# Four graph layers and a Mamba block on one core: the depthwise convolution of chunks 1 to 5 on VectorE, and eight buffer pairs for GpSimd

### What is the reference?

```python
h = relu(adj @ x @ gcn_w + gcn_b)          # [4096, 128], then a layernorm with gain and bias
xz = h @ w_in                              # w_in: [128, 512]
xc, z = xz[:, :256], xz[:, 256:]
xpad = pad(xc, ((3, 0), (0, 0)))           # three rows of zeros ahead of the first
xconv = sum(xpad[k:k + L] * conv_w[:, k] for k in range(4)) + conv_b
u = silu(xconv)
dbc = u @ w_xp
dt = softplus(dbc[:, :8] @ w_dt + b_dt)
B, C = dbc[:, 8:24], dbc[:, 24:]
dA = exp(dt[:, :, None] * A[None])         # 16 states a channel
dBu = dt[:, :, None] * B[:, None, :] * u[:, :, None]
# scan over the 4096 rows: hst = dA * hst + dBu;  ys = hst @ C
y = (ys + u * D_skip) * silu(z)
return y @ w_out
```

### Which lines change?

The convolution of the first chunk and of the last two stays on TensorE. For chunks 1 to 5 TensorE makes only the plain projection of each half into PB, and VectorE makes the convolution from there: one pass with the last tap and the bias, then for each other tap a multiply-add over the columns that lie in the chunk and a tiny one over the first columns, whose inputs are the last three of the chunk before, kept in a new tile `past`. ScalarE's copy of the first half out of PB falls away, and its silu waits for VectorE. Before the first turn TensorE projects the last three columns of chunk 0 again, and VectorE copies them to `past`. Separately, dBu gets two more buffer pairs: six in the second chunk, eight from the third on. The new step functions are called in the turns that the last hunk lists.

```diff
@@ -1295,7 +1296,7 @@
             z2_pairs = [[cut(CH) for _ in range(NH)] for _ in range(4)]
             cwb = [z2_pairs[0][0], z2_pairs[0][1]]
             cw_all = z2f[:, at[0] - 8 * CH:at[0] - 6 * CH].rearrange("p (d k) -> p d k", k=K)
-            w_pairs = z2_pairs + [region(1)[2:4], region(1)[6:8]]
+            w_pairs = z2_pairs + [region(1)[i:i + 2] for i in (2, 6, 0, 4)]
             osb = qf[:, 0:CH]
             h_all = qf[:, CH:2 * CH + K - 1]
             hT = h_all[:, K - 1:]
@@ -1321,7 +1322,9 @@
 
             def pair(t):
 
-                return t % 4 if t < S else (t - S) % len(w_pairs)
+                if t < S:
+                    return t % 4
+                return (t - S) % 6 if t < 2 * S else t % 8
 
             def pair_before(t):
 
@@ -1351,6 +1354,14 @@
             def sp_bank(k, n, h):
 
                 return decay((k - 1) * S + n + 1, h)
+
+            def conv_on_pe(k):
+
+                return k == 0 or k > 5
+
+            def xz_before(k):
+
+                return sum(3 if conv_on_pe(j) else 2 for j in range(k))
 
             def steps(table, t):
 
@@ -1387,12 +1398,20 @@
                     if i == 0:
                         pe.wait_ge(m["hT_sb"], k + 1)
                     else:
-                        pe.wait_ge(m["xz_sb"], 3 * k + 1)
+                        pe.wait_ge(m["xz_sb"], xz_before(k) + 1)
                     nc.tensor.matmul(PB[:, :], win[:, DI + i * P:DI + (i + 1) * P], hT, start=True, stop=True)\
                         .then_inc(m["xz_ps"], 1)
                 elif step in ("x0", "x1"):
                     i = int(step[1])
-                    pe.wait_ge(m["xz_sb"], 3 * k + 2 + i)
+                    if conv_on_pe(k) or i == 0:
+                        pe.wait_ge(m["xz_sb"], xz_before(k) + 2 + i)
+                    else:
+                        pe.wait_ge(m["conv_rdy"], NH * (k - 1) + 1)
+                        pe.wait_ge(m["past_rdy"], NH * k + 1)
+                    if not conv_on_pe(k):
+                        nc.tensor.matmul(PB[:, :], win[:, i * P:(i + 1) * P], hT, start=True, stop=True)\
+                            .then_inc(m["xz_ps"], 1)
+                        return
                     for j in range(K):
                         last = nc.tensor.matmul(PB[:, :], wink[:, j, i * P:(i + 1) * P], h_all[:, j:j + CH],
                                                 start=(j == 0), stop=(j == K - 1))
@@ -1471,13 +1490,22 @@
                         act.wait_ge(m["o_ps"], 2)
                     nc.scalar.copy(o["zs"][i], PB[:, :]).then_inc(m["xz_sb"], 1)
                 elif step == "x0":
+                    if not conv_on_pe(k):
+                        return
                     act.wait_ge(m["xz_ps"], 4 * k + 3)
                     nc.scalar.activation(o["u"][0], PB[:, :], ACT.Identity, bias=cb[:, 0:1]).then_inc(m["xz_sb"], 1)
                 elif step == "silu":
-                    act.wait_ge(m["xz_sb"], 3 * k + 3)
-                    nc.scalar.activation(o["u"][0], o["u"][0], ACT.Silu).then_inc(m["u_rdy"], 1)
-                    act.wait_ge(m["xz_ps"], 4 * k + 4)
-                    nc.scalar.activation(o["u"][1], PB[:, :], ACT.Silu, bias=cb[:, 1:2]).then_inc(m["u_rdy"], 1)
+                    if conv_on_pe(k):
+                        act.wait_ge(m["xz_sb"], xz_before(k) + 3)
+                        nc.scalar.activation(o["u"][0], o["u"][0], ACT.Silu).then_inc(m["u_rdy"], 1)
+                        act.wait_ge(m["xz_ps"], 4 * k + 4)
+                        nc.scalar.activation(o["u"][1], PB[:, :], ACT.Silu, bias=cb[:, 1:2]).then_inc(m["u_rdy"], 1)
+                    else:
+                        act.wait_ge(m["xz_sb"], xz_before(k) + 2)
+                        for h in range(NH):
+                            act.wait_ge(m["conv_rdy"], NH * (k - 1) + h + 1)
+                            act.wait_ge(m["past_rdy"], NH * k + h + 1)
+                            nc.scalar.activation(o["u"][h], o["u"][h], ACT.Silu).then_inc(m["u_rdy"], 1)
                     nc.scalar.copy(h_all[:, 0:K - 1], h_all[:, CH:CH + K - 1]).then_inc(m["carried"], 1)
                     for h in range(NH):
                         nc.scalar.activation(o["zs"][h], o["zs"][h], ACT.Silu).then_inc(m["zs_rdy"], 1)
@@ -1500,6 +1528,8 @@
                         act.wait_ge(m["sp_exp"], NH * k + h + 1)
                         if k:
                             free(act, (k - 1) * S + SP_P + 1, h)
+                        else:
+                            act.wait_ge(m["past_rdy"], NH)
                         nc.scalar.activation(sp_bank(k, SP_P, h)[:, :], ev[h], ACT.Identity, bias=1.0)\
                             .then_inc(m["sp_p"], 1)
                 else:
@@ -1572,9 +1602,11 @@
                     pool.wait_ge(m["wk_rdy"], K)
                 pool.wait_ge(b_in[t % BUFS], 16 * (t // BUFS + 1))
                 before = pair_before(t)
-                if before is None and pair(t) >= 4:
+                if before is None and pair(t) in (4, 5):
                     pool.wait_ge(m["dA_rdy"], NH * S)
                     pool.wait_ge(m["dBu_rdy"], NH * S)
+                if before is None and pair(t) in (6, 7):
+                    pool.wait_ge(m["o_ps"], 1)
                 for h in range(NH):
                     if before is not None:
                         pool.wait_ge(m["summed"], summed(before) + h + 1)
@@ -1603,6 +1635,27 @@
                 if step == "stats":
                     dve.wait_ge(m["h_rdy"], k + 1)
                     bn_of(seq, hbuf, 0, mvs, m["hvar"])
+                elif step in ("conv0", "conv1"):
+                    if conv_on_pe(k):
+                        return
+                    h = int(step[4])
+                    cv = o["u"][h]
+                    dve.wait_ge(m["xz_ps"], 4 * k + 3 + h)
+                    if h == 0:
+                        dve.wait_ge(m["ax_ps"], k + 2)
+                        dve.wait_ge(m["past_rdy"], NH * k)
+                    seq(nc.vector.tensor_scalar(cv, PB[:, :], cw[:, h, K - 1:K], cb[:, h:h + 1], ALU.mult, ALU.add))
+                    for j in range(1, K):
+                        tap = cw[:, h, K - 1 - j:K - j]
+                        seq(nc.vector.scalar_tensor_tensor(out=cv[:, 0:j], in0=past[:, h, K - 1 - j:K - 1], scalar=tap,
+                                                           in1=cv[:, 0:j], op0=ALU.mult, op1=ALU.add))
+                        if j == K - 1:
+                            nc.vector.tensor_copy(past[:, h, :], PB[:, CH - K + 1:CH]).then_inc(m["past_rdy"], 1)
+                        ins = nc.vector.scalar_tensor_tensor(out=cv[:, j:], in0=PB[:, 0:CH - j], scalar=tap,
+                                                             in1=cv[:, j:], op0=ALU.mult, op1=ALU.add)
+                        if j < K - 1:
+                            seq(ins)
+                    ins.then_inc(m["conv_rdy"], 1)
                 elif step == "a":
                     for h in range(NH):
                         dve.wait_ge(m["sp_p"], NH * k + h + 1)
@@ -1712,6 +1765,11 @@
                     pe_prep(pe, 0, "hT")
                     pe_ax(pe, 1, 72, 96)
                     pe.wait_ge(m["wk_rdy"], K)
+                    pe.wait_ge(m["hT_sb"], 1)
+                    for h in range(NH):
+                        last = nc.tensor.matmul(decay(0, 0)[:, h * (K - 1):(h + 1) * (K - 1)], win[:, h * P:(h + 1) * P],
+                                                h_all[:, CH:CH + K - 1], start=(h == 0), stop=(h == NH - 1))
+                    last.then_inc(m["past_ps"], 1)
                     for i, step in enumerate(("z0", "z1", "x0", "x1", "dbc", "dt0", "dt1")):
                         pe_prep(pe, 0, step)
                         pe_ax(pe, 2, 12 * i, 12 * (i + 1))
@@ -1787,7 +1845,11 @@
                     for j in range(K):
                         nc.vector.tensor_tensor(wink[:, j, :], win[:, 0:DI], cw_all[:, :, j], ALU.mult)\
                             .then_inc(m["wk_rdy"], 1)
-                    for step in ("stats", "a", "bc"):
+                    dve_prep(dve, seq, 0, "stats")
+                    dve.wait_ge(m["past_ps"], 1)
+                    nc.vector.tensor_copy(past[:, :, :], decay(0, 0)[:, 0:NH * (K - 1)]
+                                          .rearrange("p (h j) -> p h j", h=NH)).then_inc(m["past_rdy"], NH)
+                    for step in ("a", "bc"):
                         dve_prep(dve, seq, 0, step)
                     for k, step in [s for t in range(-4, 0) for s in steps(DVE_STEPS, t)]:
                         dve_prep(dve, seq, k, step)
@@ -1810,7 +1872,7 @@
         PE_STEPS = [("h", -3), ("hT", 0), ("z0", 1), ("z1", 2), ("x0", 3), ("x1", 5), ("dbc", 8), ("dt0", 9), ("dt1", 10)]
         ACT_STEPS = [("h", -2), ("hn", 0), ("hT", 1), ("z0", 2), ("z1", 3), ("x0", 5), ("silu", 7), ("stage", 9),
                      ("dt0", 10), ("dt1", 11), ("exp", 11), ("p", SP_P), ("ln", SP_LN)]
```

(5 more changed lines are left out.)

### Where does the old version spend its time?

How to read it: one execution, slowest core, us unless ns; L and a number is a source line. 1 busy time by engine, 2 the same in 40 slices (tenths; PEclk the granted TensorE clock), 3 DMA queues, 4 the chain that set the end, 5 groups by cost and what they waited for, 6 DMA issues and landing times.

```text
span 1282.9 us, 16979 instructions
## 1 busy us (share of the span) xinstructions
PE 1069.8 (83%) x5955; PEld 593.9 (46%) x5955; DVE 896.9 (70%) x1771; ACT 560.1 (44%) x1068; POOL 552.3 (43%) x517
## 2 busy tenths in 40 slices
PE   5567666699999499999898998989899897969674
PEld 3466666466666255555343433434344343323231
DVE  4888888553434568787702688597886969898984
ACT  5788888410000210000015474565665656767541
POOL 0000000200000000101001799989797988999993
PEclk9755665599999799999999899999899998888887
DMA  9789989000000000000001243334343333343431
GB/s 306 275 292 321 321 313 334 29 1 1 1 1 1 2 1 1 1 1 1 17 1 43 91 138 110 132 108 139 100 131 103 127 128 122 135 132 133 148 130 37
DMA packets 64396, 141.37 MB, mean 110 GB/s; under 512 B 8744, under 2 KB 13616, under 8 KB 64304
## 3 DMA queue, kind: packets, MB, share of 16 engines
q1 hardware_dynamic: 64304, 140.22, 32.3%
HBM read 137.57 MB, written 2.62 MB: 109 GB/s over the span
## 4 chain that ended last, share of the span: by engine, by line
PE 22%; issue 9%; DVE 9%; POOL 8%; ACT 2%; DVEq 0%; POOLq 0%; ACTq 0%
PE bank L1427 9%; PE bank L589 6%; POOL z L1581 3%; PE bank L1397 3%; DVE bank L1628 2%; POOL z L1589 2%; POOL big L1581 1%; DVE z L1635 1%; DVE bn L1594 1%; POOL big L1589 1%; PE bank L1412 1%; DVE bank L1642 1%; PE bank L1391 1%; PE bank L1403 1%; DVE big L1635 1%
## 5 line engine op out<-in xcount | busy, mean ns | idle before, releaser
L1581 POOL TENSOR_TENSOR z<-big 128x512 f32<-128x512 f32 x184 | 228.7, 1269 | 17.1 <-PE bank L1427 16.6
L1427 PE MATMUL bank<-z,ident 128*128 128x512 f32 x368 | 194.3, 663 | 44.8 <-DVE z L1635 39.2
L589 PE MATMUL bank<-big,z 128*128 128x512 fp8e4 x768 | 184.1, 387 | 6.6 <-PEq L597 3.9
L611 PE MATMUL bank<-z,big 128*128 128x387 bf16 x1024 | 171.7, 330 | 17.0 <-DVE z L663 17.0
L1539 ACT ACTIVATE bank<-big,alog 128x512 f32<-128x512 f32 x256 | 166.3, 684 | 37.6 <-DVE big L1617 24.1
L484 PE MATMUL bank<-z,big 128*128 128x384 bf16 x1024 | 173.6, 328 | 3.3 <-DVE z L538 3.3
L348 PE MATMUL bank<-ident_bf,q_mem 128*128 128x128 bf16 x1024 | 118.5, 288 | 65.4 <-DVE q_mem L398 65.3
L367 ACT CAST big<-bank 128x1024 fp8e4<-128x1024 bf16 x128 | 126.6, 1023 | 50.2 <-PE bank L348 50.0
L1628 DVE TENSOR_TENSOR_SCAN bank<-bank,state,z 128x512 f32<-128x512 f32 x94 | 116.4, 1279 | 38.7 <-ACT bank L1539 16.7
L611 PEld LDWEIGHTS bank<-z,big 128*128 128x128 fp8e4 x1024 | 99.8, 98 | 88.8 <-DVE z L663 17.4
L1427 PEld LDWEIGHTS bank<-z,ident 128*128 128x128 f32 x368 | 74.8, 210 | 137.7 <-DVE z L1635 64.7
(11 more groups left out here) (176 smaller groups left out, 1333.8 us busy)
## 6 DMA issues: line engine op xcount, KB each, us to landing
z<-in_adj_dram SPq DMA_DIRECT2D x128, 512.0 KB, 5.9
big<-bc_rows SPq DMA_DIRECT2D x256, 256.0 KB, 3.5
out_dram<-q_mem SPq DMA_DIRECT2D x8, 256.0 KB, 2.4
z<-in_L_gnn_conv_w_dram SPq DMA_DIRECT2D x1, 512.0 KB, 3.6
bc_rows<-big SPq DMA_DIRECT2D x8, 64.0 KB, 2.4
win<-in_L_gnn_w_in_dram SPq DMA_DIRECT2D x1, 256.0 KB
wout<-in_L_gnn_w_out_dram SPq DMA_DIRECT2D x1, 128.0 KB
w0T<-in_L_gnn_W_dram SPq DMA_DIRECT2D x1, 64.0 KB, 1.8
```

Of the source, the lines that this page charges most:

```text
L589: last = nc.tensor.matmul(l3_bank(k)[:, :], z1[:, jb, part * D:(part + 1) * D], at8[:, 4 * k:4 * k + 4, jb, :], start=(i == 0), stop=(i == ...
L611: last = nc.tensor.matmul(bank[r % 8][:, 0:ZW - 1], at8[:, r, jb, :], z2[:, jb, 0:ZW - 1], start=(jb == 0), stop=(jb == T - 1))
L1427: nc.tensor.matmul(Y[h][:, :], ident[:, :], w_pairs[pair(t)][h], start=first_of_chunk(t), stop=last_of_chunk(t)).then_inc(m["summed"], 1)
L1581: nc.gpsimd.tensor_tensor(w_pairs[pair(t)][h], own(c)["dtu"][h], bs[t % BUFS], ALU.mult)\
```

### How long did it take before?

| | value |
|---|---|
| time, median of 3 | 1282.32 us (1279.9 to 1286.98) |
| profiled execution, its own time | 1284.67 us |
| its span | 1282.9 us |
| mean granted TensorE clock | 0.885 of full speed |
| TensorE busy | 1069.8 us (83%) |
| VectorE busy | 896.9 us (70%) |
| ScalarE busy | 560.1 us (44%) |
| GpSimd busy | 552.3 us (43%) |

### What was expected?

TensorE was taken to bound the first part of each middle chunk. Five chunks gaining 3 us give 15 us; about 1 us from pairs and 1 us start cost; 1282 - 15 = 1267, given as 1268 us, between 1256 and 1284.

### What happened to the run time?

The kernel now needs 2.7% more time.

| | time |
|---|---|
| before | 1284.34 us median (1279.9 to 1286.98, 4 runs) |
| after | 1317.03 us median (1312.29 to 1325.24, 4 runs) |
| ratio | 1.0266, 95% interval 1.024 to 1.0293 |

The change makes the kernel slower by 2.7% (the quotient of the two medians alone is 1.0255, inside the interval). The profiled execution has a span of 1310.4 us (1282.9 before). The runs after also lie further apart: 12.95 us between the fastest and the slowest, against 7.08 us. The profiled one is the fastest of the four, at 1312.29 us.

A forecast was written before the change was run, and what follows sets the result against it.

The forecast's parts named there:

- Where TensorE is the limit: First 44 us of a middle chunk: TensorE, busy 43.61 us, sets the pace and loses about 5.2 us in chunks 0 to 4.
- GpSimd as a floor at 41 us: First part of a chunk: GpSimd, busy 40.85 of 44 us, stays at about 41 us, so only 3 us are gained.
- VectorE's new work: Passes, multiply-adds at about 0.76 us and tiny operations at 0.2 us add 7.6 us a chunk, making its first part 39.4 us.
- The gain of 3 us a chunk: Chunks 0 to 4: all three engines meet at 40 to 41 us, so 5 x 3 = 15 us are gained.
- The way to the other side: Fixed order puts VectorE's 7.6 us on the path; chunks grow 2 to 3 us, about 1294 us; slower by over 0.5%: 0.12.
- The eight pairs: dBu buffers: they spare GpSimd some waits for TensorE's sums, not work, and give about 1 us in the last chunks.

### Why the prediction of a faster kernel was wrong

The prediction was 1268 us (1256 to 1284), with a chance of 0.68 for faster; the kernel takes 1317.03 us, against 1284.34 before: slower by 2.66% (2.4% to 2.93%).

**The main cause.** For each half of a chunk VectorE makes three tiny multiply-adds over 1, 2 and 3 columns, with both inputs in SBUF: the kept columns and the result so far. While GpSimd works on SBUF operands, such an operation is held up, and now and then it is held up through many GpSimd operations in a row. The 30 of them took 35.8 us, two of them alone 11.92 and 9.62 us. The six that began with no GpSimd operation under way took 0.22 us; the 24 others took 0.34 us or more and ended within 0.022 us of the end of a GpSimd operation. With one input of each taken from PSUM, and the same shapes, order and waits, all 30 took 6.6 us (217 to 221 ns each), though 28 of them began during a GpSimd operation, and the kernel took 1276.25 us: 0.56% faster than before, not 2.7% slower. It made no difference which of the two inputs came from PSUM: with the other one the times were 215 to 219 ns and 1279.34 us. No run changed GpSimd's work; its part is read from the timelines. The Trainium skill, page "SBUF — State Buffer", section "Who interferes with whom", states it: a VectorE instruction with two SBUF inputs contends with a GpSimd instruction that reads SBUF. This trace agrees on which operations are held, at 219 ns free and up to 11,916 ns held.

**Where TensorE is the limit.** Right. The prediction took TensorE as the bound of the first part of a chunk (busy 43.61 of 44 us) and its saving as 5.2 us a chunk. With the convolution off TensorE, and only one pass a half left to VectorE, the kernel took 1257.47 us against 1283.88 before, and chunks 0 to 4 were shorter by 26.05 us: 5.2 us each in the mean, 4.3 to 6.5 one by one. Against the kernel before, it also spares ScalarE one copy a chunk, and the two were not tried apart.

**GpSimd as a floor at 41 us.** Wrong. The prediction let GpSimd end the gain at about 41 us in the first part of a chunk, since it was busy 40.85 of 44 us there. In the kernel with one pass GpSimd did the same work in shorter chunks, busy 64.41 of 65.70 us in one of them. Before, it had been idle for about 8 us of each middle chunk of 72 to 74 us. The busy time of a part is no floor for an engine that can run ahead and make up for it in the rest; that of the whole chunk (64.4 us) is.

**VectorE's new work.** This is the step that failed. The large passes were priced rightly, 0.76 us each: they took 0.74 to 0.79 us. The tiny operations and the copy were put at 0.2 us each, by estimate from no row. The copy took 0.16 us, and the tiny ones take 0.22 us where nothing holds them up, but beside GpSimd the means for 1, 2 and 3 columns were 2.82, 0.35 and 0.41 us. VectorE's busy time in chunk 2 rose by 17.3 us (58.67 to 75.96) and not by the 7.6 us of the sum. No row of the trace before could price them: VectorE's instructions in the Mamba turns take at most one tensor input from SBUF, so none ran beside GpSimd in this form. The sum gave the operations a price by their small size, but what they took depended on where the operands lie and on what another engine does.

**How the hold-up spread.** The tiny operations took 29.2 us more than with one input from PSUM, and chunks 0 to 4 together 32.9 us more (392.61 against 359.76). VectorE, ScalarE and TensorE follow one another. Over the hold-up of 11.92 us and the work behind it, ScalarE waited 17.15 us for VectorE's product:

```profile
818.63 0.16 ACT L1551 COPY state<-bank 128x1 f32<-128x1 f32 x1 [17.15 <-DVE big L1688]
```

GpSimd, which had used up its lead, then waited 8.15 us. The chunks with a long hold-up took 82.40 and 83.77 us, those without 75.22 and 75.17 us, against 69.52 to 71.72 us once nothing was held. So the short hold-ups alone cost 3.5 to 3.8 us in chunks 3 and 4, and a chunk with a long one lost 12 to 13 us. Part of the loss is TensorE's clock. In the 11.9 us of the long hold-up in chunk 1 TensorE was busy 2.30 us; its granted clock was 0.72 of full speed in the mean there and 0.62 in the 9.3 us behind it, and in all of chunk 1 0.89, against 1.00 with nothing held, where its busy time was 60.22 and not 63.31 us. How much of the loss this made was not separated.

**The gain of 3 us a chunk, had the tiny operations cost 0.2 us.** Too large. With them at 0.22 us, chunks 0 to 4 were 8.8 us shorter than before, 1.8 us each in the mean, and the timed runs 7.6 us shorter, not 15. VectorE's taps cost 3.5 us a chunk against the kernel with one pass, out of about 5.8 us of work left out there (three large at 0.75 and three tiny at 0.22, twice). Part of it is the order: TensorE's second projection stands behind VectorE's first half (1.20 us idle), and its sum behind the product that follows the second (1.58 us idle). TensorE's timeline with the tiny operations reading PSUM, with the idle time in brackets:

```profile
872.49 1.13 PE L1412 MATMUL bank<-q_mem,win 128*128 128x512 f32 x2 [1.20 <-DVE big L1654]
...
885.24 1.98 PE L1446 MATMUL bank<-big,ident 128*128 128x512 f32 x4 [1.58 <-DVE big L1688]
```

**The way to the other side.** The prediction named fixed order as the strongest way to a slower kernel, at 1294 us. That was not what happened: with the order kept and the hold-ups gone, the kernel is faster than before.

**The eight pairs.** They were put at about 1 us of gain. With them and the convolution left on TensorE the kernel took 1288.82 us, 0.4% more than before (0.27% to 0.52%), while its chunks 0 to 4 kept their length to 0.1 us. From chunk 5 to the end it took 214.3 us, against 214.2, so the gain of 1 us did not show in the last chunks either. Of the 4.9 us, 2.1 lie in the span from the first to the last instruction (1284.2 against 1282.1 us) and 2.8 outside it; their cause is open. With six pairs in place of eight the changed kernel took 1309.92 us, with two long hold-ups as before, so the two more pairs are not what holds VectorE up.

### What carries over to other kernels?

Before moving work to VectorE while GpSimd is busy, list for each new instruction how many of its tensor inputs lie in SBUF, however small it is: an instruction with two can wait for GpSimd, and where the other engines wait for VectorE in turn, as here, the wait falls on the time in full (29.2 us of waits, 32.9 us in the chunks). Here it was enough that one of the two came from PSUM. The profile charges it as busy time of the instruction; a mean duration out of line with the number of elements, or a maximum far above the median, is the sign to look at GpSimd's timeline beside it. And an engine's busy time in one part of a repeating pattern does not bound that part, if the engine runs ahead there: take the whole period.

### What did the runs show of the hardware that was not expected?

The wait does not always end with the GpSimd operation under way. Most of the tiny operations with two SBUF inputs got through within 1.32 us, about one GpSimd operation (1.27 us). But in the profiled execution of the changed kernel two (11.92 and 9.62 us), and in that with six buffer pairs two more (11.96 and 10.09 us), waited through eight to ten of them, and each of the four ended within 0.02 us of the end of an unbroken run of GpSimd operations, when GpSimd itself had to wait. The Trainium skill, page "SBUF — State Buffer", section "SBUF: two separate sides", has whichever of the two instructions starts first get the shared pair of ports for the whole instruction, while the other fully blocks. The short waits agree with that. For the long ones the measurement decides: a waiting VectorE instruction can be passed over many times in a row. What decides whether it gets in between two GpSimd operations stays open, and was not tried. Where the long waits fall can shift as well: in chunks 1 and 2 with eight pairs, in chunks 1 and 3 with six, with 392.6 us for the five chunks in both. Whether their number differs from one execution to the next, and makes the times after lie further apart, no trace here shows.
